# A gated-slot-attention layer and feed-forward on 8 cores: the token-major keys come from transposing DMAs instead of TensorE, with W1 waits, W2 tile order and value slots changed

**Profiler page.** The page is one execution under the profiler, slowest core; times in us unless marked ns, Lnnn a source line. Parts: engine busy times, 40 slices in busy tenths (PEclk is TensorE's granted clock), DMA queues, the critical chain, the costliest instruction groups (busy, mean ns, idle before and its releaser), DMA issues.

```text
span 1553.9 us, 25718 instructions; the slowest of 8 cores (1541.4 to 1553.9 us)
## 1 busy us (share of the span) xinstructions
PE 1499.0 (96%) x8448; PEld 724.0 (47%) x8448; DVE 704.4 (45%) x1383; ACT 563.8 (36%) x1095; POOL 519.3 (33%) x817
## 2 busy tenths in 40 slices
PE   4999999999999998898999999999999999999997
PEld 2455555555555554443444444444444444444443
DVE  0145454544444445662363463462552542642632
ACT  1555555555555555531141131230330320321310
POOL 2056666665666665532301201101102102002002
PEclk9999999999999999999999999999999999999999
DMA  9925557554646466878103104004022021022001
GB/s 140 157 69 105 106 113 136 110 118 98 120 113 116 105 120 112 153 160 267 55 1 96 42 1 112 25 3 120 14 39 97 1 69 68 1 82 82 14 28 54
DMA packets 78093, 132.82 MB, mean 85 GB/s; under 512 B 45422, under 2 KB 49548, under 8 KB 76044
## 3 DMA queue, kind: packets, MB, share of 16 engines
q1 hardware_dynamic: 65292, 88.72, 21.1%
q0 software_dynamic: 12672, 42.47, 17.6%
HBM read 114.89 MB, written 50.36 MB: 106 GB/s over the span
## 4 chain that ended last, share of the span: by engine, by line
PE 89%; DMA 4%; DVE 3%; issue 2%; ACT 1%; POOL 1%; DVEq 0%; POOLq 0%; ACTq 0%; SPq 0%
PE ps L641 27%; PE ps L478 26%; PE ps L453 13%; PE ps L498 7%; PE ps L469 6%; PE ps L436 2%; DMA xc<-xt 2%; DMA w<-w2b_scr 2%; PE ps L461 2%; PE ps L601 1%; PE ps L631 1%; PE ps L483 1%; DMA w<-w 1%; PE ps L521 1%; DVE otm L698 1%
## 5 line engine op out<-in xcount | busy, mean ns | idle before, releaser
L478 PE MATMUL ps<-x1t,w 128*128 128x512 bf16 x2048 | 446.0, 379 | 8.5 <-DMA w<-w 5.8
L478 PEld LDWEIGHTS ps<-x1t,w 128*128 128x128 bf16 x2048 | 199.5, 98 | 248.2 <-issue 9.7
L873 ACT ACTIVATE sn<-ps,fwork 128x512 bf16<-128x512 f32 x256 | 175.8, 687 | 258.3 <-PE ps L478 247.3
L683 DVE SCALAR_TENSOR_TENSOR uu<-sn,fwork,ps 128x512 bf16<-128x512 bf16 x256 | 191.0, 746 | 127.1 <-ACT sn L873 127.1
L641 PE MATMUL ps<-w,ach 128*128 128x512 bf16 x992 | 222.1, 382 | 4.3 <-DMA w<-w2b_scr 4.3
L416 POOL TENSOR_TENSOR small<-small 128x1 f32<-128x1 f32 x31 | 6.0, 193 | 651.0 <-DVE yp L799 651.0
L641 PE MATMUL ps<-w,acl 128*128 128x512 bf16 x992 | 219.2, 379 | 0.0
L967 ACT ACTIVATE junky<-yp 128x1024 bf16<-128x1024 f32 x31 | 32.7, 1056 | 413.8 <-DVE yp L799 400.8
L799 DVE SCALAR_TENSOR_TENSOR yp<-ps,xr 128x512 f32<-128x512 f32 x64 | 41.8, 689 | 264.5 <-PE ps L641 235.2
L641 PEld LDWEIGHTS ps<-w,ach 128*128 128x128 bf16 x992 | 97.5, 98 | 124.0 <-issue 9.1
L641 PEld LDWEIGHTS ps<-w,acl 128*128 128x128 bf16 x992 | 97.1, 98 | 117.0
(11 more groups left out here) (126 smaller groups left out, 1578.3 us busy)
## 6 DMA issues: line engine op xcount, KB each, us to landing
xres<-x SPq DMA_DIRECT2D x32, 512.0 KB, 6.3
x1f_scr<-x1f SPq DMA_DIRECT2D x32, 512.0 KB, 3.9
xr<-x1f_scr SPq DMA_DIRECT2D x32, 512.0 KB, 3.2
y<-yp SPq DMA_DIRECT2D x31, 512.0 KB, 2.6
xc<-xt POOLq DMA_DIRECT2D x8, 1024.0 KB, 11.6
x1b_scr<-x1f POOLq DMA_DIRECT2D x32, 256.0 KB, 7.6
w2b_scr<-w POOLq DMA_DIRECT2D x16, 512.0 KB, 10.5
w<-w POOLq DMA_DIRECT2D x16, 512.0 KB, 12.6
```

Of the source, the lines that this page charges most:

```text
L478: k = mm(out[:], w1[f // 8][:, f % 8, dc, :], x1t[:, dc, :], start=dc == 0, stop=dc == 7)
L683: v.scalar_tensor_tensor(uu[m % 2][:], sn[m % 2][:], CC[:, f:f + 1], ps[bank[n]][:], ALU.mult, ALU.add).then_inc(S["dv_u"], 1)
L873: act(sn[m % 2][:], src[:], AF.Sin, scale=0.1, bias=BS[:, f:f + 1]).then_inc(S["ac_fill"], 1)
```

**Starting point.**

- three timed runs, us: 1556.57, 1684.53, 1703.31
- the profiled execution's own time, us: 1555.5
- its span (slowest core, 7), us: 1553.9
- spans of the 8 cores, us: 1541.4 to 1553.9
- granted TensorE clock of the cores, mean: 0.994 to 0.996
- busy: PE, DVE, ACT, POOL: 96%, 45%, 36%, 33%
- chain that ended last: PE, DMA, DVE: 89%, 4%, 3%

**Task.**

```python
q, k = silu(x @ Wq), silu(x @ Wk);  v = x @ Wv
f = log_sigmoid(x @ Wf) / 8;  s = 1 - exp(f)            # per head, 64 slots
# step over tokens t, per head:
hk = hk * exp(f_t) + k_t[:, None] * s_t[None, :]
p  = softmax((q_t * K**-0.5) @ hk)
hv = hv * exp(f_t)[:, None] + s_t[:, None] * v_t[None, :]
o_t = p @ hv
x1 = layernorm(x + (rms_normalise(o) * g).reshape(..., H * V) @ Wo)
hidden = x1 @ W1 + b1
act = relu(hidden + phase * imag * sin(theta + 0.1 * hidden))   # per column of hidden
y  = layernorm(x1 + act @ W2 + b2)
```

**Modification.** The key tile `kf` is laid out as [128, 4 token tiles, 8 feature blocks, 128 tokens], so that one token tile is contiguous, and a transposing DMA from SyncE writes it token-major into a ring of four `ktm` tiles; it is issued two steps ahead of its use. TensorE's transposes of the keys and VectorE's copy are gone. The W1 tiles of the first chunk wait for the DMA of their own two columns instead of for all four of a quarter; the first two token tiles of W2 are worked in halves of 16 columns, (0-15 of tile 0, 0-15 of tile 1, 16-31 of tile 0, 16-31 of tile 1); the second value product of the next step moves from the end of a step to its middle in most steps; ScalarE's log of the gate and some evictions change place.

```diff
@@ -75,12 +75,12 @@
     qf = [at("qf%d" % i, 84 + 16 * i, [128, 8, 512], BF16) for i in range(2)]
-    kf = [at("kf%d" % i, 92 + 16 * i, [128, 8, 512], BF16) for i in range(2)]
+    kf = [at("kf%d" % i, 92 + 16 * i, [128, 4, 8, 128], BF16) for i in range(2)]
     x1t = at("x1t", 132, [128, 8, 512], BF16)
...
     vt = [at("vt%d" % i, 144 + 2 * i, [128, D], BF16) for i in range(2)]
-    ktm = at("ktm", 148, [128, D], BF16)
+    ktm = [at("ktm%d" % i, kb, [128, 8, 128], BF16) for i, kb in enumerate((148, 199, 201, 203))]
     lg = at("lg", 150, [128, 256], F32)
@@ -142,16 +142,20 @@
         if u < 4:
-            return [qk_item(1, 8 + 2 * u), None, qk_item(1, 9 + 2 * u), None]
+            return [qk_item(1, 8 + 2 * u), ("v", u + 1, 1), qk_item(1, 9 + 2 * u), None]
         if u < NU - 4:
-            return [qk_item(u // 4 + 1, 4 * (u % 4) + i) for i in range(4)]
+            qk = [qk_item(u // 4 + 1, 4 * (u % 4) + i) for i in range(4)]
+            return qk if u % 4 == 3 else [qk[0], ("v", u + 1, 1), qk[1], qk[2]]
         w = [("w1", 0, 4 * (u - NU + 4) + i) for i in range(4)]
...
+        if u < 4:
+            return [("z", u + 1), ("v", u + 1, 0), None]
         if u < NU - 4:
-            return [("z", u + 1), ("v", u + 1, 0), ("v", u + 1, 1)]
+            return [("z", u + 1), ("v", u + 1, 0),
+                    ("v", u + 1, 1) if u % 4 == 3 else qk_item(u // 4 + 1, 4 * (u % 4) + 3)]
         if u + 1 < NU:
@@ -183,6 +187,9 @@
+    kt_uses = {u: sum(1 for w in range(u + 1) if w % 4 == u % 4 and has_update(w)) for u in range(NU)}
@@ -238,8 +246,21 @@
+            def key_transpose(u):
+                if u % 4 == 0:
+                    e.wait_ge(S["ac_fill"], idx[("k", u // 4, 7)] + 1)
+                if u >= 4:
+                    e.wait_ge(S["pe_D"], updates_before(u - 3))
+                e.dma_start(out=ktm[u % 4][:], in_=kf[u // 4 % 2][:, u % 4].rearrange("p f t -> p (f t)"),
+                            transpose=True).then_inc(S["d_kT%d" % (u % 4)], 16)
+            key_transpose(0)
+            key_transpose(1)
             decay(0)
             for u in range(NU):
+                if u + 2 < NU and has_update(u + 2):
+                    key_transpose(u + 2)
                 if u >= 2:
@@ -356,7 +377,7 @@
                     e.wait_ge(S["pe_fill"], idx[("v", NU - 1, 1)] + 1)
-                e.dma_start(out=w1[b][:, f:f + 2], in_=w1_h.ap()[:, 2 * i:2 * i + 2]).then_inc(S["d_w1_%d" % b], 16)
+                e.dma_start(out=w1[b][:, f:f + 2], in_=w1_h.ap()[:, 2 * i:2 * i + 2]).then_inc(S["d_w1_%d" % i], 16)
@@ -472,8 +493,8 @@
                         e.wait_ge(S["d_x1t"], 16 * (c + 1))
-                    if c == 0 and f % 8 == 0:
-                        e.wait_ge(S["d_w1_%d" % (f // 8)], 64)
+                    if c == 0 and f % 2 == 0:
+                        e.wait_ge(S["d_w1_%d" % (f // 2)], 16)
                     for dc in range(8):
@@ -518,16 +539,9 @@
                     for kc in range(2):
-                        k = mm(ps[2][:, h * 128:(h + 1) * 128], k_[:, 2 * h + kc, t0:t0 + 128],
+                        k = mm(ps[2][:, h * 128:(h + 1) * 128], k_[:, u % 4, 2 * h + kc, :],
                                q[:, 2 * h + kc, t0:t0 + 128], start=kc == 0, stop=kc == 1)
...
-                if has_update(u):
-                    if u >= 2:
-                        e.wait_ge(S["dv_res"], 2 * (u - 1))
-                    for i in range(8):
-                        k = tr(psb[4][:, i * 128:(i + 1) * 128], k_[:, i, t0:t0 + 128], i == 0, i == 7)
-                    k.then_inc(S["pe_kT"], 1)
                 product(f[0])
@@ -544,11 +558,13 @@
                 if has_update(u):
-                    e.wait_ge(S["dv_kt"], updates_before(u) + 1)
+                    e.wait_ge(S["d_kT%d" % (u % 4)], 16 * kt_uses[u])
+                    if u >= 2:
+                        e.wait_ge(S["dv_res"], 2 * (u - 1))
                     for h in range(4):
...
                             mm(ps[4][:, (2 * h + kc) * 64:(2 * h + kc + 1) * 64],
-                               ktm[:, (2 * h + kc) * 128:(2 * h + kc + 1) * 128],
+                               ktm[u % 4][:, 2 * h + kc, :],
                                pp[u % 2][:, h * 64:(h + 1) * 64], start=True, stop=True)
@@ -625,6 +641,22 @@
                         e.wait_ge(S["dv_res"], 2 * NU)
+                    if g < 2:
+                        if g == 1:
+                            continue
+                        for f0, t2 in ((0, 0), (0, 1), (16, 0), (16, 1)):
+                            for f in range(f0, f0 + 16):
+                                if t2 == 0 and f in (0, 16, 28, 30, 31):
+                                    e.wait_ge(S["dv_act"], {0: 18, 16: 28, 28: 30, 30: 31, 31: 32}[f])
+                                if t2 == 0 and f % 8 == 0:
+                                    e.wait_ge(S["d_w2_%d" % (f // 8)], 16)
+                                for half in range(2):
+                                    k = mm(ps[4 + 2 * t2 + half][:], actv(f)[:, t2 * 128:(t2 + 1) * 128],
+                                           w2[f // 8][:, f % 8, half * 512:(half + 1) * 512], start=f == 0, stop=f == 31)
+                                    if f == 31:
+                                        k.then_inc(S["pe_y"], 1)
+                        continue
                     if g == NU - 1:
@@ -635,8 +667,6 @@
                             e.wait_ge(S["dv_act"], 32 * c + {0: 18, 16: 28, 28: 30, 30: 31, 31: 32}[f])
-                        if g == 0 and f % 8 == 0:
-                            e.wait_ge(S["d_w2_%d" % (f // 8)], 16)
                         for half in range(2):
@@ -715,18 +745,16 @@
                 tails = [[it for it in its if it is not None and it[0] == "w1"]
-                         for its in ([fills(u)[0]], mids(u)[:2], fills(u)[1:] + mids(u)[2:])]
+                         for its in ([fills(u)[0]], mids(u)[:1], mids(u)[1:2], fills(u)[1:],
+                                     mids(u - 1)[2:] if u >= 1 else [])]
                 nup = updates_before(u)
...
                                 ).then_inc(S["dv_Sm"], 1)
-                if upd:
-                    v.wait_ge(S["pe_kT"], nup + 1)
-                    v.tensor_copy(ktm[:], psb[4][:]).then_inc(S["dv_kt"], 1)
                 if u >= 4:
                     normalise_out(u - 1)
-                for it in tails[0]:
+                for it in tails[4] + tails[0]:
                     w1_tail(*it[1:])
@@ -739,6 +767,8 @@
                     normalise_out(u - 1)
+                for it in tails[1]:
+                    w1_tail(*it[1:])
                 if upd:
@@ -762,7 +792,7 @@
                                 eb[u % 2][:].rearrange("p (h m) -> p h m", h=4), ALU.mult).then_inc(S["dv_p2"], 1)
-                for it in tails[1]:
+                for it in tails[2]:
                     w1_tail(*it[1:])
@@ -775,7 +805,7 @@
                     residual(u - 1)
-                for it in tails[2]:
+                for it in tails[3]:
                     w1_tail(*it[1:])
@@ -853,15 +883,17 @@
                         s.wait_ge(S["pe_L"], 4 * (c - 1))
-                        s.wait_ge(S["pe_kT"], updates_before(4 * (c - 1)))
-                    act((kf if kind == "k" else qf)[c % 2][:, f, :], src[:], AF.Silu).then_inc(S["ac_fill"], 1)
+                        s.wait_ge(S["pe_D"], updates_before(4 * (c - 1)))
+                    if kind == "k":
+                        act(kf[c % 2][:, :, f, :], src[:].rearrange("p (a t) -> p a t", a=4), AF.Silu
+                            ).then_inc(S["ac_fill"], 1)
+                    else:
+                        act(qf[c % 2][:, f, :], src[:], AF.Silu).then_inc(S["ac_fill"], 1)
                 elif kind == "z":
...
                     act(lg[:], src[:, 0:256], AF.Exp, scale=-1.0).then_inc(S["ac_fill"], 1)
-                    s.wait_ge(S["ac_fill"], n + 1)
-                    act(lg[:], lg[:], AF.Ln, bias=1.0).then_inc(S["ac_Lg"], 1)
                 elif kind == "v":
@@ -872,6 +904,10 @@
+            def gate_log(u):
+                s.wait_ge(S["ac_fill"], idx[("z", u)] + 1)
+                act(lg[:], lg[:], AF.Ln, bias=1.0).then_inc(S["ac_Lg"], 1)
@@ -898,6 +934,7 @@
             evict(("z", 0))
+            gate_log(0)
             evict(("v", 0, 0))
@@ -905,21 +942,26 @@
                 evict(f[0])
+                if u + 1 == NU:
+                    evict(m[0])
                 s.preload_act_table_set(EXP_SET)
+                if NU - 4 <= u < NU - 1:
+                    evict(m[0])
                 s.wait_ge(S["dv_sub"], u + 1)
...
                 if u + 1 < NU:
-                    evict(m[0])
+                    if u < NU - 4:
+                        evict(m[0])
+                    gate_log(u + 1)
                     evict(m[1])
...
                 if u + 1 == NU:
-                    evict(m[0])
                     evict(m[1])
...
                     evict(f[1])
```

(5 more changed lines are left out.)

**After the run.** The kernel now needs 0.78% less time.

The changed kernel takes 1544.07 us (median of 7 executions), the kernel before 1556.37 in the same comparison. Executions in which one die ran at a lower clock are left out of the ratios and of every time that follows: without them it is 1543.4 us against 1555.9, a ratio of 0.9922 with a 95% interval of 0.991 to 0.9935. It is faster by 12 us. The forecast was 1533 us, 23 under the 1556 of before.

The account below looks back on a forecast made before the run. TensorE was taken to bound the attention stage; 13.5 us of transposes plus 5 + 4 + 1.5 of waits gave 24 us off, 1 us added: 1556 - 24 + 1 = 1533 us, range 1521 to 1552.

Parts of the forecast that it names:

- Key transposes off TensorE, 13.5 us: Attention stage: eight key transposes per step leave TensorE's program, 0.45 us each step, 13.5 us over 30 steps.
- Waits for W1 and W2, 9 us: TensorE's waits for W1 pieces (5.8 us) and W2 (4.3 us) should nearly vanish, counted as 5 + 4 us.
- 1.5 us for tails: At the W1 tiles, perhaps half of the 2.6 us wait for VectorE goes with the reordered tails; counted as 1.5.
- "1 us in all" for the added DMAs: SyncE's queue: one 256 KB transposing DMA per step, estimated 3.3 us, mostly fits; late state or delayed pieces add 1 us.
- the decay row: Contrary case: transposing DMA holds the queue 13 us, row and key state some 2 us late in 30 steps; near 1595 us.

**Why the forecast had the direction right and twice the size.**

**The main cause of the outcome.** The change made the kernel 12 us faster (1555.9 to 1543.4) and not 23, because its first two transposing DMAs, issued from 32 us on while the weights were still loading, cost the start of the attention stage: the second step began at 88.7 us instead of 78.3 (means of eight cores). Of these 10.3 us, 3.4 were a wait for the second half of Wv, 4.3 a wait for the key tile, and 2.3 were lost because TensorE ran at the lower of its two clock levels. With only those two key tiles put back on TensorE the kernel took 1529.3 us, 14 us less, and the second step began at 77.8 us. Whether the same two DMAs, issued behind the weight loads, would do as well was not run.

**Two errors of opposite sign.** The forecast missed a cost: undoing the two losses, by the two key tiles on TensorE and a later transpose of x1, brought the kernel to 1527.1 us, 16 us less. It also left out a gain of nearly 5 us from the moved value product and ScalarE's evictions. So the total came out nearer to the forecast than its parts did; that is luck.

**Key transposes off TensorE, 13.5 us: right in size, not in every step.** The forecast read 0.45 us per step and multiplied by 30. A step with all key tiles on TensorE took 18.90 us and one with the DMA 18.45. The kernel with the DMA for all but two tiles and the x1 transpose moved took 1527.1 us, against 1539.2 with every tile on TensorE: 12.2 us for 28 tiles, where 28 times 0.45 is 12.6. That the two agree so well is in part chance. Step by step (means of eight cores) 21 steps became 0.45 us shorter each and step 3 became 2.2 us shorter, but steps 2, 4, 16 and 28 to 30 gained less than 0.1: there TensorE mostly waits for another engine, and the wait grew as the transposes left (in step 4 from 1.04 to 1.49 us, for ScalarE). In sum 11.7 us.

**Waits for W1 and W2, 9 us, and 1.5 us for tails: the waits went, but the terms were mis-sized.** No wait for W1 or W2 is left on any core. Steps 28 to 30 became 5.5 us shorter and the stretch from step 31 to the end 2.9 us (means of eight cores): 8.4 us, and the same with all key tiles on TensorE. The two waits of before, though, were only 3.0 and 2.5 us in the mean. By core they were 0.5 to 5.8 us for W1 and 1.1 to 4.3 for W2, and the forecast had read both on core 7, the slowest, where they were 10.1 us together. The term for the tails did not come: over these stretches the waits for VectorE's `uu` grew from 3.5 to 5.0 us in the mean. What made up for it was not in the forecast: 2.8 us of waits for the masked scores and 1.5 for a ScalarE eviction went, 2.5 more for the normalised output came, and the time lost at the lower clock fell from 3.0 to 1.9 us. All waits together fell by 5.7 us. The remaining 1.6 of the 8.4 us are not accounted for.

**The value slots: left out of the sum.** The forecast did not price the move of the second value product. With all key tiles on TensorE the normal step still took 0.16 us less than before (18.90 against 19.06), and steps 1 to 3 took 50.5 us against 53.0. The first part fits what the trace of before shows ahead of the step's late product: it had to wait for a key eviction that ScalarE started only at 450.94 us, after a table load of 1.28 us; now a value eviction that is done before that load frees the bank. For steps 1 to 3, the three waits of 1.1 us that TensorE had for the softmax weights, one per step, are gone, as the value product now stands ahead of them; and 0.6 of the 2.5 us are that three cores of the kernel before had a stretch at the lower clock there (54.1 us, the others 52.4). Not all is gain: step 4 takes 20.05 us in every kernel with the change and took 19.06 before. Together these are worth nearly 5 us. No run undid this part alone, so the split between the slots and ScalarE's evictions is read from traces and not tested.

**"1 us in all" for the added DMAs: the step that failed.** The forecast took a quarter of the 13.2 us of a 1 MB transpose, 3.3 us, and looked for room in a normal step. For a normal step that held: the median key transpose held the queue for 1.47 us and landed 7.7 us after its issue, two steps ahead of its use, and no normal step lost anything. Over the whole kernel the term was not 1 us but some 16. What it did not ask is what else is in flight when the first ones are issued:

```profile
L255 SPq DMA_TRANSPOSE ktm<-kf x30: 1245/1469/42432, 32.1 to 598.1; - x30
...
DMA to landing us min/median/max: 5.5/7.7/48.0
```

The columns are shortest, median and longest, in ns on SyncE's queue and in us to landing. The longest, 42.4 us, is the second, issued at 33.7 us. On all eight cores the first key tile landed 0.1 to 0.2 us after Wo, the last of the weights (on core 4 at 79.4 and 79.2 us). Three things follow from it on the path: TensorE waits for the tile (3.7 us on the slowest core, 2.7 to 5.7 over the eight); the weight load that the second value product needs comes up to 5.6 us later (that wait was 0 on all eight cores with the two tiles on TensorE); and matmuls behind the waits run slow. The granted clock in 5-us stretches of the changed kernel's core 4:

```profile
65.00:70.00 5.00, 0.24 (x1) 0.14 (x2) 0.00 (x0) 0.36 (x2) 1.03 (x2) 0.68 0.85 164
70.00:75.00 5.00, 5.00 (x22) 2.30 (x21) 0.69 (x1) 1.55 (x2) 0.00 (x0) 0.64 1.28 139
75.00:80.00 5.00, 1.29 (x20) 0.79 (x17) 1.27 (x3) 2.62 (x4) 0.00 (x0) 1.00 1.04 63
80.00:85.00 5.00, 5.00 (x23) 2.46 (x20) 1.95 (x4) 1.06 (x3) 0.41 (x2) 0.66 0.10 25
```

(busy time and count for PE, weight load, VectorE, ScalarE and GpSimd, then granted clock, DMA share, GB/s.) The clock is 0.64 and 0.66 after stretches with 0.24 and 1.29 us of matmul in five: parts of them ran at the lower of the two levels, 1.2 GHz. With the two tiles on TensorE the same stretches show 1.00. The Trainium skill, "TensorE: Matmul & The Clock Gate", section "What's actually happening", says that an idle array falls back to half its clock and needs sustained work to return; this trace agrees, with eight matmuls in 3.57 us instead of 1.89 behind the wait of 5.16.

**The collision in step 11, also not foreseen.** The forecast named the decay row as the thing that could come late, but as an evil of every step. It came late where a 1 MB transpose of 13.2 us and a key transpose of 5.1 us stood in SyncE's queue one behind the other: five of eight cores lost 2 to 7 us there, and with the 1 MB transpose six steps later none did. The time hardly followed (1542.4 us, within the noise of 1543.4), and the start was still lost there (the second step began at 89.7 us). In the profiled execution of that kernel, 1546.0 us, one core caught the same wait in step 29, with the DMA engines full (DMA share 1.07 from 580 to 600 us); for the other executions there is no trace.

**Was it a good trade as made?** No: with all key tiles left on TensorE and the rest of the change kept, the kernel took 1539.2 us. The transposing DMAs cost 4 us net as placed (1.4 in the mean of the eight cores), and gain 12 once the first two tiles stay on TensorE and the x1 transpose moves.

**What to carry to other kernels.**

A transfer's price in a quiet stretch says nothing about its price at the start: before work is moved to a DMA, find its first use and ask what is loading then; the first tiles can keep the old way. Where one queue carries both bulky and small urgent transfers, add up everything that can stand ahead of the urgent one in the worst step, not in the usual one. Read a wait on all cores before it goes into a sum for the slowest of eight.

**What the runs showed of the hardware.**

- One transposing DMA of 256 KB from SBUF to SBUF held SyncE's queue for a median of 1.47 us, 5.1 us behind a 1 MB transpose, and 42.4 us while GpSimd's queue was loading weights (DMA share 1.11 from 32 to 76 us on core 4). The first key tile landed only 0.1 to 0.2 us after the last weight, on all eight cores. The Trainium skill, "DMA: Bandwidth & Descriptors", section "Issuing engines are not separate DMA queues", says that transfers started by SyncE, ScalarE and GpSimd end up on the same 16 DMA engines and interleave; the trace agrees: SyncE's transpose took 48 us to land beside GpSimd's loads, and Wv's load landed in 54.3 us instead of 49.6.
- It moves the bytes in small packets: the page counts 109771 packets against 78093 of before, so 30 key tiles of 256 KB add about 1056 packets each, nearly 250 bytes a packet.
- A wait of TensorE of 3.7 to 5.2 us cost more than itself: the granted clock of the 5-us stretches around it was 0.64 to 0.68, and the 24 matmuls of 512 columns behind the two waits took 2.8 us more than at full clock (3.57 and 4.70 us against 1.89 and 3.62).
